# A chain of four adapter layers: one more exact weight piece, gathers and splits in another order, and warm-up products in the second layer

**Trace summary.** How to read it: one execution, slowest core, us unless ns; L and a number is a source line. 1 busy time by engine, 2 the same in 40 slices (tenths; PEclk the granted TensorE clock), 3 DMA queues, 4 the chain that set the end, 5 groups by cost and what they waited for, 6 DMA issues and landing times.

```text
span 65.2 us, 782 instructions; the slowest of 8 cores (62.9 to 65.2 us)
## 1 busy us (share of the span) xinstructions
PE 53.1 (81%) x289; PEld 41.2 (63%) x289; DVE 34.0 (52%) x53; ACT 30.4 (47%) x54; POOL 12.6 (19%) x14
## 2 busy tenths in 40 slices
PE   2999979907996999999899999896559999609940
PEld 2996343204654755899798798475259999409830
DVE  2020120010389999999847849782278733692120
ACT  2600300000599399785367591842649363902320
POOL 4018200000180003889884000000000000000000
PEclk9999999999999999999999999999965557999998
DMA  0995899999999999999999999500000000000003
GB/s 0 233 264 152 291 335 283 299 239 369 347 370 324 356 315 331 349 341 304 276 320 250 260 333 302 205 20 0 0 0 0 10 5 0 0 0 0 0 32 129
DMA packets 3939, 12.46 MB, mean 191 GB/s; under 512 B 664, under 2 KB 920, under 8 KB 3936
## 3 DMA queue, kind: packets, MB, share of 16 engines
q1 hardware_dynamic: 3392, 11.27, 55.0%
q0 software_dynamic: 400, 1.14, 6.8%
q10 hardware_dynamic: 144, 0.01, 0.2%
HBM read 12.16 MB, written 0.26 MB: 190 GB/s over the span
## 4 chain that ended last, share of the span: by engine, by line
DMA 35%; PE 22%; issue 13%; POOL 9%; ACT 6%; SPq 5%; DVE 4%; POOLq 2%
DMA w_raw<-gu 21%; PE banks L544 20%; DMA l_a_raw<-l_a,index 14%; SPq L266 5%; ACT w_hl L310 3%; POOL l_b_raw L285 3%; POOL l_a_raw L285 3%; DVE w_hl L425 3%; POOL w_raw L285 2%; POOLq L111 2%; PE banks L639 2%; ACT l_b_rows L310 1%; ACT x_raw L310 1%; ACT out_nat L310 1%; DVE x_nat L465 1%
## 5 line engine op out<-in xcount | busy, mean ns | idle before, releaser
L425 DVE TENSOR_TENSOR w_hl<-w_raw,w_hl 128x1024 fp32r<-128x1024 f32 (+2 forms) x18 | 19.5, 1091 | 10.4 <-ACT w_hl L310 9.9
L544 PE MATMUL banks<-w_hl,x_hl 128*128 128x256 f32 (+2 forms) x96 | 21.2, 359 | 0.9 <-ACT w_hl L310 0.8
L310 ACT ACTIVATE w_hl<-w_raw 128x1024 fp32r<-128x1024 f32 (+2 forms) x18 | 16.8, 942 | 8.5 <-DMA w_raw<-gu 8.4
L544 PEld LDWEIGHTS banks<-w_hl,x_hl 128*128 128x128 f32 x96 | 16.1, 217 | 3.2 <-DVE w_hl L425 1.3
L544 PE MATMUL banks<-w_raw 128*128 128x512 f32 x16 | 8.5, 659 | 2.6 <-DMA w_raw<-gu 2.6
L544 PE MATMUL banks<-w_hl,act_hl 128*128 128x256 f32 x60 | 9.2, 295 | 0.4 <-ACT w_hl L310 0.3
L544 PEld LDWEIGHTS banks<-w_hl,act_hl 128*128 128x128 f32 x60 | 7.7, 189 | 1.8 <-ACT w_hl L310 0.9
L285 POOL DMA_INDIRECT l_a_raw<-l_a,index x4 | 6.3, 1584 | 10.0 <-DMA w_raw<-gu 6.2
L544 PEld LDWEIGHTS banks<-w_raw 128*128 128x128 f32 x16 | 2.9, 206 | 7.0 <-DMA w_raw<-gu 4.4
L544 PE MATMUL banks<-warm 128*128 128x256 f32 x20 | 4.6, 423 | 1.2 <-DVE warm L467 1.2
L544 PEld LDWEIGHTS banks<-warm 128*128 128x128 f32 x20 | 4.3, 328 | 1.2 <-DVE warm L467 1.2
(11 more groups left out here) (65 smaller groups left out, 51.0 us busy)
## 6 DMA issues: line engine op xcount, KB each, us to landing
w_raw<-gu SPq DMA_DIRECT2D x7, 512.0 KB, 12.8
w_raw<-down_pairs SPq DMA_DIRECT2D x5, 512.0 KB, 16.1
w_raw<-l_w SPq DMA_DIRECT2D x4, 512.0 KB, 14.2
w_raw<-gu SPq DMA_DIRECT2D x2, 704.0 KB, 17.4
w_raw<-piece SPq DMA_DIRECT2D x1, 448.0 KB, 5.9
w_raw<-piece SPq DMA_DIRECT2D x1, 320.0 KB, 3.1
out<-out_nat SPq DMA_DIRECT2D x2, 128.0 KB, 1.7
w_raw<-down_tail SPq DMA_DIRECT2D x1, 192.0 KB
```

What stands on the lines that cost most here:

```text
L310: return nc.scalar.activation(dst, src, ACT.Copy)
L425: return nc.vector.tensor_tensor(dst, src, hi.bitcast(F32), ALU.subtract)
L544: return nc.tensor.matmul(dst, stationary, moving, start=start, stop=True, skip_group_check=True)
```

**Starting point.**

- median of 3 runs: 68.24 us (67.81 to 68.51)
- the profiled execution's own time: 67.42 us
- its span, slowest core (of 62.9 to 65.2): 65.2 us
- busy: TensorE, VectorE, ScalarE: 53.1, 34.0, 30.4 us
- read from HBM by that core: 12.16 MB
- mean granted TensorE clock, cores: 0.945 to 0.973

**Task.**

```python
# layer 0: gated MLP, every product with an adapter
gate = x @ W_gate.T + 0.5 * (x @ A_gate[i].T) @ B_gate[i].T
up   = x @ W_up.T   + 0.5 * (x @ A_up[i].T)   @ B_up[i].T
act  = silu(gate) * up
x = x + act @ W_down.T + 0.5 * (act @ A_down[i].T) @ B_down[i].T
# layer 1 (the first small layer): adapter alone
x = x + (x @ B[j].T) @ A[j].T
# layer 2
x = x + x @ W.T + 0.5 * (x @ lora_A[k]) @ lora_B_w.T
# layer 3
x = x + x @ base_weight.T + base_bias + (x @ lora_A_w[m].T) @ lora_B_w[m].T
```

**Change tried.** Piece 5 is no longer split: TensorE multiplies it as float32, after pieces 0 to 4 and the gate/up adapter's first product. The gather of the gate/up adapter rows waits until piece 2 has landed, the rows of two tables are padded (304 to 320 and 1376 to 1408 columns), and the gathers of the small layers start after piece 7 and piece 9 where they started after piece 10. Pieces 18 and 19 are split in halves. The list of splits, adapter copies and activations of ScalarE and VectorE has a new order; in it x is copied and transposed ahead of the splits of piece 19. TensorE has 12 warm-up products at the start where it had 20, and 1 + 1 + 6 + 2 new ones in the first small layer; the two transposes of x there stand together. Left out of the diff: the bookkeeping of places and counts.

```diff
...
+EXACT = C0 + [5]
...
-SPLIT = C1 + C2 + DOWN + W2 + W3
+SPLIT = [n for n in C1 if n not in EXACT] + C2 + DOWN + W2 + W3
...
+UNITS = [(n, None) for n in SPLIT[:-5]] + [(n, i) for n in SPLIT[-5:] for i in range(2)]
...
+L0_A_COLS, GU_B_COLS = 320, 1408
...
             gather("l0_a", l0_a_raw[:, :])
+            pool.wait_ge(w_landed[2], 16)
             gather("gu_b", gu_b_raw[:, :])
-            pool.wait_ge(w_landed[6], 16)
+            pool.wait_ge(w_landed[7], 16)
             gather("down_b", w_raw[TAIL:P, TAIL_AT:TAIL_AT + HID])
-            pool.wait_ge(w_landed[10], 16)
             gather("l1_a", l1_a_raw[:, :])
             gather("l1_b", l1_b_raw[:, :])
+            pool.wait_ge(w_landed[9], 16)
             gather("l2_a", l2_a_raw[:, :])
             gather("l3_a", l3_a_raw[:, :])
             gather("l3_b", l3_b_raw[:, :])
...
                 act.wait_ge(w_landed[u[0]], 16)
                 if u[0] in W2 + W3:
-                    act.wait_ge(gate_up_done, 2)
+                    act.wait_ge(gate_up_done, 2 if u[0] in W2 else 3)
...
-            unit_hi(5, None)
             act.wait_ge(low_done, LOW_N["gu"])
             act.wait_ge(index_landed, 16)
             for w in range(2):
                 nc.scalar.activation(t_gu[w][:, :], low("gu", slice(0, ROWS)), ACT.Copy,
                                      scale=gu_scale[w]).then_inc(t_hi, 1)
-            b_hi_rows(gathered["gu_b"], gu_b_chunk(gu_b_rows, slice(0, GU_B_ROWS), 0),
-                      gu_b_chunk(gu_b_raw, slice(0, GU_B_ROWS), 0))
             unit_hi(6, None)
-            b_hi_rows(gathered["gu_b"], gu_b_chunk(gu_b_rows, slice(0, GU_B_ROWS), 1),
-                      gu_b_chunk(gu_b_raw, slice(0, GU_B_ROWS), 1))
+            gu_b_hi(0)
             unit_hi(7, None)
+            gu_b_hi(1)
+            unit_hi(8, None)
             silu(0)
-            b_hi_rows(gathered["gu_b"], gu_b_chunk(gu_b_rows, slice(0, GU_B_ROWS), 2),
-                      gu_b_chunk(gu_b_raw, slice(0, GU_B_ROWS), 2))
-            unit_hi(8, None)
+            gu_b_hi(2)
             a_hi("l0_a", down_a_cols, l0_a_raw[:, GU_A:GU_A + (FT - 1) * RANK], RANK)
+            unit_hi(9, None)
             act_hi_part(0, CHUNK_TILES[0])
-            unit_hi(9, None)
+            unit_hi(10, None)
             silu(1)
-            unit_hi(10, None)
             act_hi_part(1, CHUNK_TILES[1])
...
             b_hi_rows(gathered["l1_b"], l1_b_rows[:, :], l1_b_raw[:, :])
-            a_hi("l2_a", l2_a_cols, l2_a_raw[:, :], RANK2)
-            a_hi("l3_a", l3_a_cols, l3_a_raw[:, :], RANK)
             unit_hi(15, 0)
             unit_hi(15, 1)
+            a_hi("l2_a", l2_a_cols, l2_a_raw[:, :], RANK2)
             unit_hi(16, 0)
+            unit_hi(16, 1)
             x_copy("down", 0)
-            act.wait_ge(x0_transposed, 1)
-            copy(x0_raw[:, tile(0, 2)], banks[:, X1_T[0], 0:HALF]).then_inc(x0_ready, 1)
-            act.wait_ge(x0_transposed, 2)
-            copy(x0_raw[:, tile(2, 2)], banks[:, X1_T[1], 0:HALF]).then_inc(x0_ready, 1)
-            unit_hi(16, 1)
+            for h in range(2):
+                act.wait_ge(x0_transposed, h + 1)
+                copy(x0_raw[:, tile(2 * h, 2)], banks[:, X1_T[h], 0:HALF]).then_inc(x0_ready, 1)
+            unit_hi(17, 0)
             act.wait_ge(low_done, LOW_N["l1"])
             copy(t_l1[:, :], low("l1", slice(0, ROWS))).then_inc(t_hi, 1)
-            unit_hi(17, 0)
+            unit_hi(17, 1)
             for h in range(2):
                 act.wait_ge(x1_transposed, h + 1)
                 x_hi_half(X1_T[h], 2 * h)
-            unit_hi(17, 1)
             b_hi_rows(l2_b_landed, l2_b_rows[0:ROWS, :], l2_b_raw[:, :])
             act.wait_ge(low_done, LOW_N["l2"])
             nc.scalar.activation(t_l2[0:2 * BLOCK, :], low("l2", slice(0, 2 * BLOCK)), ACT.Copy,
                                  scale=L2_SCALE).then_inc(t_hi, 1)
             act.wait_ge(t_hi, T_HI_N["l2"] - 1)
             copy(t_l2[ROWS:P, :], t_l2[0:BLOCK, :]).then_inc(t_hi, 1)
-            unit_hi(18, None)
+            a_hi("l3_a", l3_a_cols, l3_a_raw[:, :], RANK)
+            unit_hi(18, 0)
+            unit_hi(18, 1)
             x_copy("l2", 0)
+            unit_hi(19, 0)
             act.wait_ge(x2_transposed, 1)
             x_hi_half(X3_T[0], 0)
-            b_hi_rows(gathered["l3_b"], l3_b_rows[:, :], l3_b_raw[:, :])
-            unit_hi(19, None)
+            unit_hi(19, 1)
             act.wait_ge(x2_transposed, 2)
             x_hi_half(X3_T[1], 2)
+            b_hi_rows(gathered["l3_b"], l3_b_rows[:, :], l3_b_raw[:, :])
...
             a_copies("l0_a", gu_a_cols, l0_a_raw[:, 0:GU_A])
-            unit_lo(5, None)
+            mid = slice(BLOCK, 2 * BLOCK)
             dve.wait_ge(t_hi, T_HI_N["up"])
             for w in range(2):
-                mid = slice(BLOCK, 2 * BLOCK)
                 nc.vector.scalar_tensor_tensor(
                     out=t_gu[w][mid, :], in0=low("gu", mid), in1=t_gu[w][mid, :].bitcast(F32),
                     scalar=gu_scale[w][mid, :], op0=ALU.mult, op1=ALU.subtract).then_inc(t_ready, 1)
+            unit_lo(6, None)
+            unit_lo(7, None)
             gu_b_lo(0)
-            unit_lo(6, None)
+            unit_lo(8, None)
             gu_b_lo(1)
-            unit_lo(7, None)
             product(0)
+            a_lo("down", down_a_cols, l0_a_raw[:, GU_A:GU_A + (FT - 1) * RANK], RANK)
+            unit_lo(9, None)
+            act_lo_part(0, CHUNK_TILES[0])
+            unit_lo(10, None)
+            product(1)
             gu_b_lo(2)
-            unit_lo(8, None)
-            a_lo("down", down_a_cols, l0_a_raw[:, GU_A:GU_A + (FT - 1) * RANK], RANK)
-            act_lo_part(0, CHUNK_TILES[0])
-            unit_lo(9, None)
-            product(1)
-            unit_lo(10, None)
             act_lo_part(1, CHUNK_TILES[1])
...
             unit_lo(13, None)
+            a_copies("l1_a", l1_a_cols, l1_a_raw[:, :])
             unit_lo(14, None)
-            a_copies("l1_a", l1_a_cols, l1_a_raw[:, :])
             dve.wait_ge(b_hi, B_N["l1"])
             lo(l1_b_rows[2 * BLOCK:ROWS, :], l1_b_raw[0:BLOCK, :], l1_b_rows[0:BLOCK, :]).then_inc(b_ready, 1)
-            a_lo("l2", l2_a_cols, l2_a_raw[:, :], RANK2)
-            a_lo("l3", l3_a_cols, l3_a_raw[:, :], RANK)
             unit_lo(15, 0)
             unit_lo(15, 1)
+            a_lo("l2", l2_a_cols, l2_a_raw[:, :], RANK2)
             unit_lo(16, 0)
+            unit_lo(16, 1)
             x_copy("down")
-            unit_lo(16, 1)
-            mid = slice(BLOCK, 2 * BLOCK)
+            unit_lo(17, 0)
             dve.wait_ge(t_hi, T_HI_N["l1"])
             lo(t_l1[mid, :], low("l1", mid), t_l1[mid, :]).then_inc(t_ready, 1)
-            unit_lo(17, 0)
+            unit_lo(17, 1)
             for h in range(2):
                 x_lo_half(X_N["x1"][h], X1_T[h], 2 * h)
-            unit_lo(17, 1)
             dve.wait_ge(b_hi, B_N["l2"])
             lo(l2_b_rows[ROWS:P, :], l2_b_raw[0:BLOCK, :], l2_b_rows[0:BLOCK, :]).then_inc(b_ready, 1)
             dve.wait_ge(t_hi, T_HI_N["l2"] - 1)
             nc.vector.scalar_tensor_tensor(
                 out=t_l2[2 * BLOCK:ROWS, :], in0=low("l2", slice(0, BLOCK)), in1=t_l2[0:BLOCK, :].bitcast(F32),
                 scalar=L2_SCALE, op0=ALU.mult, op1=ALU.subtract).then_inc(t_ready, 1)
-            unit_lo(18, None)
+            a_lo("l3", l3_a_cols, l3_a_raw[:, :], RANK)
+            unit_lo(18, 0)
+            unit_lo(18, 1)
             x_lo_half(X_N["x2"][0], X3_T[0], 0)
+            x_copy("l2")
+            unit_lo(19, 0)
+            x_lo_half(X_N["x2"][1], X3_T[1], 2)
+            unit_lo(19, 1)
             dve.wait_ge(b_hi, B_N["l3"])
             lo(l3_b_rows[2 * BLOCK:ROWS + 1, :], l3_b_raw[2 * BLOCK:ROWS + 1, :],
                l3_b_rows[2 * BLOCK:ROWS + 1, :]).then_inc(b_ready, 1)
-            unit_lo(19, None)
-            x_copy("l2")
-            x_lo_half(X_N["x2"][1], X3_T[1], 2)
...
-                    k, w = n - 1, raw_piece(n)
-                    mm(gate_bank(0), x_raw(k), w[:, 0:HID])
-                    last = mm(up_bank(0), x_raw(k), w[:, HID:2 * HID])
+                    c, k, w = (0, n - 1, raw_piece(n)) if n in C0 else (1, n - C1[0], raw_piece(n))
+                    mm(gate_bank(c), x_raw(k), w[:, 0:HID], start=(k == 0))
+                    last = mm(up_bank(c), x_raw(k), w[:, HID:2 * HID], start=(k == 0))
...
-            keep_warm(20)
+            keep_warm(12)
...
+            gu_exact(5)
             pe.wait_ge(x_lo, X_N["x"])
-            gu_split(5, 0)
-            gu_split(5, 1)
             gu_split(6, 0)
             gu_split(6, 1)
-            gate_up_lora(0)
             gu_split(7, 0)
             gu_split(7, 1)
-            act_transpose(0)
+            gate_up_lora(0)
             gu_split(8, 0)
             gu_split(8, 1)
             gate_up_lora(1)
+            act_transpose(0)
             gu_split(9, 0)
+            gu_split(9, 1)
```

(46 more changed lines are left out.)

**Predicted.** It took the middle as bound by TensorE and the two splitting engines, not bytes, and the last 20 us as a hand-over chain; 1.5 + 0.8 + 1.4 + 1.3 = 5.0 us, from 68.24 to 63.2 us, range 61.2 to 65.7.

**After the run.** Change in run time: -9.2%.

The changed kernel takes 61.89 us (median; 61.46 to 62.34), the kernel before 68.38 us (67.81 to 68.83) beside it: ratio 0.908, 95% interval 0.891 to 0.925, or 6.5 us less. The profiled execution took 61.48 us with spans of 58.4 to 59.6 us over the cores, where before they were 62.9 to 65.2 us. Where the times spread, the conclusions rest on the stretches of the profiled execution.

A forecast was written before the change was run, and what follows sets the result against it.

The forecast's parts named there:

- Third layer: Layer 3: TensorE's 2.17 us wait for x goes as its copy precedes piece 19's split, still needed before the last products; 1.3 us.
- Clock in the first small layer: From 42 us: ten warm-up products hold TensorE's clock, 2.3 us less; 6 chances in 10 on the slowest core, so 1.4 us.
- Both transposes together: First small layer: sending both transposes of x together saves one round trip, and the t_l1 wait comes earlier; 0.8 us.
- Up to 42 us: Start to 42 us: piece 5 unsplit and the earlier adapter gather together save 1.5 us.
- The first term: Up to 42 us: piece 5 unsplit removes a ScalarE copy and VectorE subtraction ahead of piece 6, where TensorE stood; 0.7 us.
- The second term: Up to 42 us: ScalarE stood 1.64 us for an adapter gather now starting some 5 us earlier; 0.8 us counted.
- The risk: Gate/up adapter gather: landing 4 us after 19.5 us delays piece 7's split; with low clock 69.2 us; slower given 0.03.

**Why the prediction was right, and which of its terms were not.**

**The main cause** of the 6.5 us is the hand-over of x from layer 2 to layer 3. Before, VectorE copied the second half of x out only after the adapter rows of layer 3 and the whole split of piece 19; TensorE stood 2.16 or 2.17 us for it on every core, and on 6 of 8 it then had the lower clock. Putting the old third-layer order back into the changed kernel gave 64.85 us in the profiled execution (median of five 65.19), 3.0 us more than the changed kernel's 61.89: 2.26 us in the wait (3.91 against 1.65 us between the two copies of x on the median core) and 1.06 us behind it (5.61 against 4.55 us until the output is copied). Moving only the copy's line ahead in the kernel before took its median from 68.17 to 65.81 us. This hand-over is thus about half of the gain.

**Third layer, forecast 1.3 us: the mechanism was right, the term was mis-sized.** The prediction took 2.17 us of waiting and gave 0.9 back, since piece 19 has to be split anyway. The split in halves fits into the time in which TensorE works on the rest, so the changed kernel gives only 0.1 us back (from VectorE's copy of x to the output copy it takes 4.55 us, and 4.45 with the old order on cores at full clock): the stretch between the two copies of x shrank by 2.31 us. And the prediction counted no clock here. The clock fell behind this wait as well: with the old order put back 5 of 8 cores took 5.60 us or more for the last stretch and 3 took 4.45 us. That is another 1.05 us. Together 3.4 us where 1.3 was forecast. The copy's line alone, moved ahead in the kernel before, brought the stretch between the copies from 3.96 to 1.69 us, nearly all of it. Moved back in the changed kernel, behind the split in halves but ahead of the adapter rows, it gives only 1.20 us of that stretch back (2.85 against 1.65 us); the rest then hangs on the halves and the place of the rows, which were not taken apart.

**Clock in the first small layer, forecast 2.3 us if held and 1.4 us on average: held, but worth less.** After the change TensorE had the full clock through layer 2 on all 8 cores of the profiled execution, where before 5 of 8 had lost it. Five profiled kernels have the ten warm-up products in the first small layer, and none of their 40 cores fell to half clock in layer 2; of the 24 cores of the three kernels without them 15 did. The price was read from the one core of the page, whose low stretch was the longest. Over the cores of the kernel before, layer 2 up to ScalarE's copy of x took 3.9 us at full clock, 4.9 to 5.0 us on four cores and 5.92 us on that one; the median gain is 0.85 us. Core 0 of the kernel before had its low stretch within these four microseconds (window, length, busy time by engine, and the granted clock third from the end; it is 1.00 in the windows on both sides):

```profile
48.00:52.00 4.00, 4.00 (x25) 3.84 (x25) 2.45 (x6) 3.03 (x7) 0.00 (x0) 0.57 0.03 6
```

So it was 4.00 x (1 - 0.57) / 0.5 = 3.4 us long, and it cost 1.0 us (4.91 against 3.92 us). The Trainium skill (TensorE: Matmul & The Clock Gate, Terms) puts the penalty at about the throttled time times the share of the clock withheld. By that rule 3.4 us would cost an estimated 1.7 us, and this trace shows 1.0; why it is less was not taken apart. Nor are the ten products the only thing that holds the clock: in the changed kernel without them 5 of 8 cores kept it, and the time was 61.89 and 62.36 us (median of all six 62.82). TensorE's pause before the product with t_l1 is there as long as before, 0.97 us, but around it TensorE has more to do (2.7 to 3.0 us busy from 44 to 48 us, where it was 2.0 to 2.5 before); whether that is why was not tried. In the kernel before the ten products alone brought 0.8 us (67.09 us, ratio 0.988).

**Both transposes together, forecast 0.8 us: close, 0.7 measured.** From ScalarE's copy of x to the first product with t_l1 it took 3.75 us where it took 4.43. With the ten products removed it still took 3.75 us, and with the products but the old order 4.44 us, so the order did it and not the products. The second pair of transposes started 1.18 us after ScalarE's copy of x where it had started 1.93 us after it, which fits the forecast's mechanism; the splits that moved in the same lists were not tried apart.

**Up to 42 us, forecast 1.5 us: 1.0 measured, and both terms were too large.** The first term, 0.7 us, was for piece 5 unsplit: TensorE would no longer stand for the split of piece 6. That step failed, and so, at this place, did the statement behind it, that the middle is not bound by bytes. Before, ScalarE waited on no core for piece 6 to land; after, it stood 0.22 to 2.13 us for it on all 8 cores, and TensorE then stood 0.37 to 2.18 us for the split, where before 7 of 8 cores had stood 0.22 to 2.34 us for that of piece 5. When TensorE multiplied act_tail with the adapter columns, near 37 us, the median core was only 0.14 us earlier (36.83 against 36.97 us). With the order of before kept up to piece 14 and the new lists behind it, x was copied 0.24 us later than after the change (42.76 against 42.52 us): so much and no more came from piece 5 unsplit, the gathers and the padding together, and executions of one order differ by as much. What each of them does alone was not tried.

The second term, 0.8 us, was for the adapter gather that ScalarE had stood for ahead of the last piece of layer 0; the prediction took TensorE to have little to do then. But TensorE was busy with earlier pieces and stood only 0.27 us on the core that the prediction read. Its last twelve products of the layer before the change (core 7) and after it (core 1):

```profile
41.82 2.19 PE L544 MATMUL banks<-w_hl,act_hl 128*128 128x256 f32 x12 [0.27 <-ACT w_hl L310]
```

```profile
41.77 1.78 PE L548 MATMUL banks<-w_hl,act_hl 128*128 128x256 f32 x12
```

From that adapter product to ScalarE's copy of x it took 6.16 to 6.73 us before, 5.82 us on every core with the old order up to piece 14 and the new lists from piece 15 on, and 5.68 us after the change: 0.55 us less on the median core. On the median core the gather wait is the smaller part of it, as one core that did not wait for the gather at all also took 6.16 us; on it, too, the adapter copies stood ahead of the split of the last piece. These 0.14 and 0.55 us make 0.7; the rest of the 1.0 us is that medians of stretches don't add up, and that this stretch moves between executions.

**The risk** was that the gate/up adapter rows, forecast near 19.5 us, would come late. Issued at 9.36 us and landing after about 9.7 us, they were there by 19.1 us, and ScalarE used them at 19.86 us with no wait.

So 5.0 us were forecast and 6.5 measured. The order of the terms was wrong: the largest was forecast third, and the one forecast largest was too large by half. That the time fell inside the range is in part luck: one term was 2.1 us too small, and the three others together were some 1.2 us too large.

**What to carry to other kernels.**

In a chain of small layers, let each engine first do what another engine waits for, and place the bulk work that is needed last behind it; here one copy behind an adapter piece and 1.2 us of split cost the median core over 2 us. A pause of TensorE had two prices here, its length and on most cores the slower clock behind it, so price a wait with the products that follow it. Before taking a split away, ask what the engine will wait for next: here it was the transfer of the next piece. And read a clock's price from all cores: the slowest core of this page had the longest low stretch, not the usual one.

**What the runs showed of the hardware.**

The same pause costs the clock on some cores and not on others. In the changed kernel without the warm-up products TensorE stood 0.97 or 0.98 us in the first small layer on all eight cores, and 3 of them lost the clock. Behind the pause of 2.16 or 2.17 us ahead of the third layer, equally long on every core, 6 of 8 had the lower clock in the kernel before and 5 of 8 in the changed kernel with the old order put back. Behind a pause of 1.09 or 1.10 us at that place, with the copy of x moved behind the split, the clock was full until the output copy on all eight.

The granted clock of the rows can be full while TensorE is slow. After the change, with 12 warm-up products at the start, its core 1 shows 1.00 throughout, but the passes of pieces 0 and 1 took twice as long as those of piece 5 (timeline, TensorE):

```profile
4.69 2.08 PE L548 MATMUL banks<-w_raw 128*128 128x512 f32 x2 [0.56 <-DMA w_raw<-piece]
...
7.64 2.08 PE L548 MATMUL banks<-w_raw 128*128 128x512 f32 x2 [0.88 <-DMA w_raw<-piece]
...
17.85 1.88 PE L548 MATMUL banks<-w_raw 128*128 128x512 f32 x4
```

Two passes in 2.08 us stand against four in 1.88 us. The Trainium skill (TensorE: Matmul & The Clock Gate, Part 1) has TensorE start at 1.2 GHz until it has been busy for a while, which these durations agree with. It cost nothing that the runs could show, as TensorE then stood 0.37 us for piece 6; whether 20 products would be better with the new front was not tried.

In one execution of the kernel before with the ten products a third level appeared on two cores of one die. Core 0 in windows, with the same columns, the clock third from the end:

```profile
4.00:12.00 8.00, 7.04 (x24) 4.04 (x24) 1.03 (x3) 0.63 (x1) 2.05 (x2) 1.00 0.96 262
12.00:16.00 4.00, 3.09 (x7) 1.16 (x6) 0.36 (x1) 0.00 (x0) 0.00 (x0) 0.89 0.97 300
16.00:30.00 14.00, 13.47 (x63) 10.13 (x62) 12.05 (x15) 10.50 (x15) 5.11 (x4) 0.81 1.01 341
```

The granted clock is 0.81 from 16 us on (up to 56 us at least), core 1 had the same, and cores 2 and 3 of that die had 0.992 and 0.968 on average. Still this core's span, 64.9 us, was only 0.5 us above the median of its die.
